# Cached key and value rows of six sequences gathered before attention instead of three, and two weight loads placed behind the first scores

## The edit

The number of sequences whose cached rows are gathered in the first block goes from 3 to 6. The nine gathers of the first three sequences move into the last three scan quarters, one behind each of the products 1, 3 and 5; the next three sequences' gathers take their place behind the scan. The waits for the memory of `bc` move to the third sequence's gather, the first that reaches into it. In the second block two sequences' cached rows are left to gather at the start instead of five. The loads of `w_o`, the first quarter of `w1` and `b2` go behind a wait for the first two scores.

```diff
-NKV1 = 3
+NKV1 = 6
...
                 if n == 0:
                     pool.wait_ge(dve_du, 4 * (NT - 1))
                     pool.wait_ge(act_exp, 32 * (NT - 1))
                     pool.wait_ge(pe_res, 2 * NCH * (NT - 1))
+                if n == 2 * NKC:
                     pool.wait_ge(dve_dbu, 8 * (4 * NT - 2))
                     pool.wait_ge(pool_hc, 8 * (4 * NT - 2))
...
                     if k == 1 and parts.gather:
                         weights(s + 6, q % 2)
-                    if isinstance(t, int) and t == NT and k < 4:
-                        n = 4 * q + k
+                    if 4 * NT - 3 <= s < 4 * NT and k in (1, 3, 5):
+                        gather_first(NKC * (s - 4 * NT + 3) + k // 2)
+                    if s >= 4 * NT and k < 4:
+                        n = 3 * NKC + 4 * q + k
                         if n < NKC * NKV1:
                             gather_first(n)
...
+                if m == 0:
+                    sp.wait_ge(pe_sc, 2)
+                    sp.dma_start(w_o[:], A["w_o"]).then_inc(s_late, 16)
+                    load_w1(0)
+                    sp.dma_start(b2[:], A["b2"].partition_broadcast(P)).then_inc(s_late, 16)
...
-            for dst, src in ((own, A["own"]), (before, A["before"]), (slot_no, A["slot_no"]), (w_o, A["w_o"]),
-                             (b1, A["b1"]), (slot_own, A["slot_own"]), (tok_no, A["tok_no"])):
+            for dst, src in ((own, A["own"]), (before, A["before"]), (slot_no, A["slot_no"]), (b1, A["b1"]),
+                             (slot_own, A["slot_own"]), (tok_no, A["tok_no"])):
                 sp.dma_start(dst[:], src).then_inc(s_late, 16)
             sp.dma_start(w_r[:], A["w_r"]).then_inc(s_late, 16)
             sp.dma_start(b_r[:], A["b_r"].partition_broadcast(P)).then_inc(s_late, 16)
-            sp.dma_start(b2[:], A["b2"].partition_broadcast(P)).then_inc(s_late, 16)
-            load_w1(0)
             pairs(sp, pair)
```

## The program it belongs to

```
x: (64, 64, 512) f32                      # 64 sequences of 64 tokens
u = einsum('bct,bcd->bdt', x, weights[cond])
x = x + selective_scan(u, softplus(dt), A, B, C, D)      # 512 channels x 16 states
q, k, v = x @ Wq, x @ Wk, x @ Wv          # 8 query heads, 4 key heads of 64
q, k = rope(rms(q)), rope(rms(k))
k_blocks[table[pos // 16], :, pos % 16] = k              # the same for v
o = softmax(q k_all, window of 256) v_all                # k_all, v_all: rows through the block table
o = o @ Wo
top 32 of each sequence's 64 tokens by o @ w_r:          # as computed, 2 x 32 per pair
    h = gelu(o_sel @ w1 + b1);  y = h @ w2 + b2          # 512 -> 2048 -> 512
x = x + scatter(y)
```

## Where the time went without the edit

| | |
|---|---|
| time, median of 3 runs | 2042.38 us (2036.72 to 2045.12) |
| profiled execution's own time | 2039.47 us |
| its span | 2037.8 us |
| PE busy | 1861.8 us (91%) |
| DVE busy | 1463.9 us (72%) |
| ACT busy | 1271.3 us (62%) |
| POOL busy | 1277.1 us (63%) |
| one step of the recurrence on DVE, and the product before it | 2.27 us, 1.19 us |
| the scan's last product on POOL (2.35 us), behind a key rotation, starts at | 953.85 us |
| gathers of cached rows in the second block | 183, 180.5 us busy on POOL |
| gathers of new rows | 192, 207.2 us busy on POOL |

### Profiler output for the unedited kernel

The page is one execution under the profiler, slowest core; times in us unless marked ns, Lnnn a source line. Parts: engine busy times, 40 slices in busy tenths (PEclk is TensorE's granted clock), DMA queues, the critical chain, the costliest instruction groups (busy, mean ns, idle before and its releaser), DMA issues.

```text
span 2037.8 us, 30310 instructions
## 1 busy us (share of the span) xinstructions
PE 1861.8 (91%) x9416; PEld 1291.0 (63%) x9416; DVE 1463.9 (72%) x2600; ACT 1271.3 (62%) x3979; POOL 1277.1 (63%) x1274
## 2 busy tenths in 40 slices
PE   4779999999999999888359999999999999999998
PEld 4667777777777777665135565665757566575765
DVE  6699999999999999996135556564646556574522
ACT  2668888888888888665235565564746556464621
POOL 2378999999999999888755554544444445450000
PEclk9799999999999999999579999999999999999999
DMA  3423333333333333321645433434334343332011
GB/s 124 183 91 126 125 112 121 132 137 137 137 137 127 112 113 125 120 84 57 185 127 181 119 96 101 118 92 134 99 103 118 103 122 99 111 108 65 28 54 46
DMA packets 135985, 229.83 MB, mean 113 GB/s; under 512 B 33747, under 2 KB 89174, under 8 KB 130962
## 3 DMA queue, kind: packets, MB, share of 16 engines
q1 hardware_dynamic: 101474, 161.71, 22.7%
q0 software_dynamic: 33024, 65.27, 11.9%
q10 hardware_dynamic: 1328, 0.91, 0.1%
HBM read 211.21 MB, written 44.70 MB: 126 GB/s over the span
## 4 chain that ended last, share of the span: by engine, by line
PE 42%; another core or an unknown queue 3%; ACT 3%; issue 2%; DVE 1%; DMA 0%; POOL 0%; DVEq 0%; SPq 0%; ACTq 0%; POOLq 0%
PE attn_psum L1768 11%; PE attn_psum L1784 9%; PE attn_psum L1680 4%; PE attn_psum L1700 4%; PE attn_psum L1687 4%; PE attn_psum L1726 3%; PE attn_psum L1671 2%; PE attn_psum L1802 2%; PE attn_psum L1661 1%; PE attn_psum L1712 1%; ACT prob L1371 1%; ACT k_t L1361 0%; ACT xh L1413 0%; DMA kv_at<-kv_scratch,new_now 0%
## 5 line engine op out<-in xcount | busy, mean ns | idle before, releaser
L883 DVE TENSOR_TENSOR_SCAN hid<-scan_psum,dbu 128x1024 f32<-128x1024 f32 x256 | 581.1, 2270 | 7.0 <-ACT scan_psum L540 7.0
L1021 PE MATMUL scan_psum<-hid,ident 128*128 128x256 f32 x2048 | 521.6, 386 | 41.8 <-POOL hid L487 41.2
L1021 PEld LDWEIGHTS scan_psum<-hid,ident 128*128 128x128 f32 x2048 | 380.8, 191 | 206.1 <-issue 105.8
L1522 DVE CUSTOM_DVE_ANT_0 prob<-attn_psum,mask 128x336 f32<-128x336 f32 x256 | 119.9, 505 | 332.3 <-PE attn_psum L1680 247.4
L487 POOL TENSOR_TENSOR hid<-hid,kv_at 128x1024 f32<-128x1024 f32 x128 | 306.2, 2405 | 32.8 <-DVE hid L883 32.2
L487 POOL TENSOR_TENSOR hid<-hid,bc 128x1024 f32<-128x1024 f32 x128 | 306.0, 2403 | 26.1 <-DVE hid L883 25.8
L1377 ACT COPY p_t<-attn_psum 112x384 f32<-112x384 f32 x256 | 122.0, 482 | 297.9 <-PE attn_psum L1687 254.2
L1305 POOL DMA_INDIRECT kv_at<-kv_scratch,new_now x192 | 207.2, 1079 | 58.8 <-issue 58.8
L1784 PE MATMUL attn_psum<-w,ffn_hid 128*128 128x512 f32 x512 | 238.9, 596 | 4.9 <-DVE y_sb L1587 4.9
L1768 PE MATMUL attn_psum<-xs_in,w 128*128 128x256 f32 x1024 | 232.6, 381 | 6.7 <-ACT xs_in L1383 5.8
L540 ACT ACTIVATE scan_psum<-kv_at,neg_a 128x252 f32<-128x252 f32 x512 | 211.6, 466 | 18.6 <-DVE hid L883 18.5
(11 more groups left out here) (203 smaller groups left out, 3093.7 us busy)
## 6 DMA issues: line engine op xcount, KB each, us to landing
kv_at<-bc_scratch SPq DMA_DIRECT2D x16, 2048.0 KB, 7.1
bc<-bc_scratch SPq DMA_DIRECT2D x16, 2048.0 KB, 7.3
q_scratch<-qg SPq DMA_DIRECT2D x32, 260.0 KB, 2.0
early<-q_scratch SPq DMA_DIRECT2D x32, 260.0 KB
x_pair<-in_x_pairs SPq DMA_DIRECT2D x32, 256.0 KB, 2.8
kv_scratch<-kvg SPq DMA_DIRECT2D x32, 256.0 KB, 2.0
a_scratch<-a_sb SPq DMA_DIRECT2D x32, 256.0 KB
w_o<-x_scratch SPq DMA_DIRECT2D x32, 256.0 KB
```

Of the source, the lines that this page charges most:

```text
L883: nc.vector.tensor_tensor_scan(hid[:, k % RING, :, :].rearrange("p n t -> p (n t)"), decay[k % 2], dbu[:, k % RING, :, :].rearrange("p n t ...
L1021: mm = nc.tensor.matmul(yc, ident[:], hid[:, k % RING, i, :], start=False, stop=(k % 4 == 3 and i == 3))
```

## Expected

VectorE was taken to pace the scan's end, and waits rather than arithmetic the start of attention. From 2042.4 us, 3 (landing) and 10 (second hole) came off and 2 (scan) was added: 2031 us, range 2019 to 2043.

## On the chip

Run time went down by 0.74%.

| | before | after |
|---|---|---|
| time, median of 10 runs each | 2046.50 us (2036.72 to 2049.76) | 2031.64 us (2020.85 to 2033.51) |
| ratio after / before | | 0.9926, 95% interval 0.9908 to 0.9945 |
| profiled execution's own time | 2039.47 us | 2038.32 us |

The kernel is 0.74% faster, 15 us. The two profiled executions differ by 1 us only, since that of before ran at the fast end of its runs and that of after above all its timed ones; so the profiles are read for what happens where, and the gain is taken from the runs.

What follows compares the result with a forecast made beforehand.

Steps and rivals of the forecast that it cites:

- the gathers' term: Start of attention: nine gathers of cached rows leave, the burst ends about 14 us earlier, saving 10 us of waiting.
- the second hole: Start of attention: a 14.63 us wait without a releaser inside the program, ending near 1041 us; 10 us were to go.
- what the holes are: Start of attention: waits of 11.40 and 14.63 us, read as the engines' own instruction loads stuck among transfers.
- Nothing off the first hole: Start of attention: the 11.40 us wait keeps its length, as the output and first weights now load inside it.
- The landing's 3 us: Start of attention: the first pair's new rows, landing in 6.85 us, no longer compete with weight loads; 3 us saved.
- That TensorE is full behind the holes: Attention after 1041 us: TensorE is full, 20.00 of 20 us busy from 1060, so the saving reaches the end.
- The scan's 2 us: End of the scan: the nine gathers add about 4.5 us per quarter to GpSimd, with 4.3 free; 2 us charged.
- The strongest way to the other side: First hole 8 us longer from weights, second unchanged, scan loses 4 us: about 2051 us; chance of slower 0.12.

## Looking back

### Why the prediction was right in the time and wrong in the mechanism

The time was forecast as 2031 us and is 2031.64 us. That it fits to 1 us is in part luck: the forecast took 11 us off 2042.4 us, the median of three runs of the kernel before, while the median of its ten runs is 2046.5 us and the change is worth 15 us.

**The main cause.** The 15 us come from a shorter run of GpSimd gathers at the start of attention, 27 of them instead of 36, with nothing but short index copies between them. From some 18 us into this run until it ends, TensorE's semaphore updates come late, by up to 26.4 us before and 15.5 us after. Moved into the scan, between products of 2.4 us, nine gathers hold nothing: no update of TensorE before 989 us is over 0.3 us late in either kernel. Nine gathers that move no rows, put at the end of the opening's run in the kernel after, brought 2031.6 us back to 2045.8 us (ratio to the kernel before 1.0005). With products and waits behind every three gathers of the opening, its gathers ended 18.3 us later than in the kernel after, and yet no update in it was held by more than 1.4 us and the first pair ended 14.0 us earlier. Where the run has no such pauses, the last updates held come out 2 to 3 us behind its end:

```
kernel                               gathers  run ends   last volley of TensorE's updates begins
before                                  36     1038.22     1041.05
weight loads moved alone                36     1037.32     1040.10
after                                   27     1026.75     1029.32
gathers moved alone                     27     1025.19     1027.39
after, 2 MB more beside                 27     1025.04     1027.44
after, nine empty gathers more          36     1039.41     1042.07
```

**The size of the gathers' term was about right.** The prediction took nine gathers at 1.28 us and 1.1 us of index copies per sequence out of the opening, about 14 us, and 10 us off the second hole. The run became 12.2 us shorter (48.4 to 36.2 us): the copies add only some 0.5 us per sequence. The hole shrank by 8.4 us. The run ended 11.5 us earlier and the engines came out of the second hole 11.7 us earlier. With the gathers moved alone the kernel took 2031.5 us, ratio 0.9937 (0.9919 to 0.9956).

**The step that failed is what the holes are.** The prediction read them as the engines' instruction loads, stuck among transfers. It took the missing releaser for a load, where the trace has a semaphore update that came up to 26 us behind the instruction that makes it. Loading 2 MB more in the opening changed nothing (2030.8 us), no instruction packet lies in either hole, and nine gathers without rows cost as much as nine with 2 MB. The forecast came out, right for a wrong reason, because both readings tie the end of the hole to the end of GpSimd's run.

**Nothing off the first hole** held: its two pieces on the chain are 1.38 and 11.40 us before, 3.74 and 8.68 us after, 12.8 and 12.4 us together.

**The landing's 3 us** were sized right where they arise, and not shown at the end. The first new rows landed in 3.63 us instead of 6.85, and in 7.16 with the weight loads back at their old place. But the weight loads moved alone gave a ratio of 0.9990 (0.9972 to 1.0008), and the gathers alone as much as both. The hole takes back what the landing saves: with the gathers alone moved, and the slow landing, the second hole is 2.15 us, with both moved 6.28, since in both kernels TensorE's updates come when the run of gathers ends.

**That TensorE is full behind the holes, and so what is won there reaches the end,** holds only in part in the profiles. The lead of the kernel after shrinks from 11.7 us to 8.9 at the end of the first pair. Its first folding product took 5.91 us, at a granted clock of 0.50 (1.2 GHz) from 1040.5 to 1047.3 us, where before it took 3.63, at 1.00 (2.4 GHz) from 1048 us. The clock after had risen to 1.00 at 1033.6 and fell back behind the two holes of 2.46 and 1.38 us, in which updates were held again, now by a run of six gathers. With the gathers alone moved it stayed at 1.00 from 1029.0 on, and the first pair ended 16.1 us earlier than before.

**The scan's 2 us** were at the upper end. From one step of the recurrence, near 688 us, to GpSimd's first instruction of attention it is 299.9 and 300.2 us in the two kernels with three sequences gathered early, and 301.6 us after; four more kernels with six gave 300.7 to 300.9 and one 302.1. So the gathers in the scan cost 0.5 to 2.2 us.

**The strongest way to the other side**, weights that lengthen the first hole by 8 us and a second hole of fixed length, did not come: the first hole kept its length and the second gave 8 us of 14.6.

**What stays open.** Why a run of gathers holds TensorE's updates is not shown. The records tell when an update arrived, and of TensorE only a modelled end; whether its products themselves finish late or only their updates travel late was not told apart. Whether it is the issuing of the gathers or what they leave in the DMA queue was not told apart either, nor was it tried how short a pause is enough. The leads over the kernel before in the profiles are not constant: that of the kernel after is 8.8 us at the end of the fourth pair, 4.5 at the twelfth and 1.1 at the end, that of the gathers alone 15.9, 13.7 and 10.0. Each is one execution, and why the lead shrinks is not shown.

### What to carry to other kernels

When an engine waits for TensorE and the releaser is missing or "remote", set the semaphore updates beside the rows before naming a cause, and look at what GpSimd issues meanwhile. Long runs of indirect gathers are dear while other engines wait for TensorE; put them singly between other GpSimd work, even on an engine that is 97% busy there, and expect to have to keep any pacing going, since the kernels that paused or waited at first paid it back in the catch-up run of 18 to 27 gathers (pacing kept up throughout was not tried). To test such a cost, put back gathers that move nothing.

### What the runs showed of the hardware that was not expected

- TensorE's semaphore updates were held by up to 22 to 28 us during a run of 36 indirect gathers on GpSimd (three kernels; 26 in the kernel before), by up to 12 to 15.5 us during one of 27 in the opening (three kernels) and by up to 24 us during one of 27 to catch up. VectorE's and ScalarE's came more than 0.3 us late at most 4 and 2 times in the whole execution of before.
- The lateness builds up: in the six kernels whose opening is one run of gathers, the last update on time comes 11 to 19 us into it and the first late one 18 to 23 us. Later ones come through singly, 2 to 4 us apart in the kernel after (1012.37 to 1021.55 us), until the rest come at once behind the run.
- The gathers need not move anything: 213 packets with 0.00 MB between 1031 and 1039 us stood beside a hole of 18.09 us.
- GpSimd products of 1.05 us, one or two behind every three gathers, and a wait of some 0.8 us for their end were enough to keep every update in the opening within 1.4 us.
- The steady stage pays too: behind each run of six gathers, 7.6 us long, the updates of a pair's value products came about 2.5 us late (at 1076.17, 1102.44, 1129.25 us in the kernel before).
